# Setup of a tokenizer in one 17-row chain, big loads on a second queue, and four buffers for down weights

**Profiler page.** The page is one execution under the profiler, slowest core; times in us unless marked ns, Lnnn a source line. Parts: engine busy times, 40 slices in busy tenths (PEclk is TensorE's granted clock), DMA queues, the critical chain, the costliest instruction groups (busy, mean ns, idle before and its releaser), DMA issues.

```text
span 1060.2 us, 22719 instructions
## 1 busy us (share of the span) xinstructions
PE 906.2 (85%) x6358; PEld 592.9 (56%) x6359; DVE 702.9 (66%) x1922; ACT 526.7 (50%) x1150; POOL 326.7 (31%) x515
## 2 busy tenths in 40 slices
PE   2499984699999999999999977279999999999950
PEld 1277772556666666666656643246666666666630
DVE  4977754579999999999899864534444444444425
ACT  1477732466666666666667744223333333333320
POOL 0000001213444444444444332313333333333330
PEclk9999996699999999999999997579999999999985
DMA  5222200000111111110111113423333333333339
GB/s 140 80 64 76 79 21 0 1 2 12 31 31 31 31 31 31 30 26 27 29 31 29 28 40 103 139 58 58 61 61 52 60 61 61 55 56 61 61 50 290
DMA packets 68732, 57.96 MB, mean 55 GB/s; under 512 B 25960, under 2 KB 60426, under 8 KB 68699
## 3 DMA queue, kind: packets, MB, share of 16 engines
q1 hardware_dynamic: 45619, 35.07, 12.4%
q0 software_dynamic: 18272, 17.83, 10.1%
q10 hardware_dynamic: 4808, 4.65, 1.3%
HBM read 29.76 MB, written 27.18 MB: 54 GB/s over the span
## 4 chain that ended last, share of the span: by engine, by line
PE 70%; DVE 12%; DMA 6%; issue 4%; ACT 4%; SPq 2%; POOL 1%; DVEq 0%; ACTq 0%; POOLq 0%
PE bank L873 17%; PE bank L888 9%; PE bank L602 4%; PE bank L564 4%; PE bank L710 4%; PE bank L748 3%; PE bank L735 3%; PE bank L732 3%; PE bank L675 3%; PE bank L880 3%; PE bank L706 3%; PE bank L773 2%; DVE pool L1262 2%; PE bank L628 2%; PE bank L791 2%
## 5 line engine op out<-in xcount | busy, mean ns | idle before, releaser
L873 PE MATMUL bank<-WH,pool 128*128 x560 | 190.6, 381 | 1.5 <-DVE pool L1685 1.1
L1698 DVE TENSOR_TENSOR pool<-bank,pool 128x256 f16<-128x256 f32 x140 | 52.9, 420 | 167.3 <-ACT pool L1137 167.3
L1473 DVE TENSOR_REDUCE pool<-bank 125x4 f32<-125x500 f32 x192 | 125.2, 674 | 15.1 <-PE bank L710 9.1
L1854 POOL DMA_INDIRECT h_rows<-pool x70 | 108.9, 1555 | 24.2 <-issue 24.2
L1046 ACT ACTIVATE pool<-bank 125x500 f32<-125x500 f32 x192 | 106.9, 613 | 10.4 <-PE bank L735 9.8
L888 PE MATMUL bank<-pool 128*128 x840 | 105.2, 274 | 2.0 <-DVE pool L1698 1.4
L873 PE MATMUL bank<-WL,pool 128*128 x280 | 106.7, 381 | 0.0
L564 PE MATMUL bank<-pool 128*128 128x256 f16 x768 | 91.6, 277 | 9.0 <-DVE pool L1262 9.0
L888 PEld LDWEIGHTS bank<-pool 128*128 128x128 f16 x840 | 75.8, 97 | 36.3 <-issue 26.1
L1147 ACT ACTIVATE pool<-bank,pool 128x256 f32<-128x256 f32 x70 | 33.2, 474 | 125.6 <-PE bank L888 125.6
L1731 POOL TENSOR_TENSOR gate_p<-mhalf 1x1 f32<-1x1 f32 x134 | 26.4, 197 | 220.1 <-DMA h_rows<-pool 129.5
(11 more groups left out here) (260 smaller groups left out, 1995.5 us busy)
## 6 DMA issues: line engine op xcount, KB each, us to landing
pool<-x_rows SPq DMA_DIRECT2D x70, 128.0 KB, 2.3
pool<-in_L_ffn_Wg SPq DMA_DIRECT2D x16, 256.0 KB, 2.6
pool<-in_L_ffn_Wu SPq DMA_DIRECT2D x16, 256.0 KB, 2.9
pool<-in_L_ffn_Wd SPq DMA_DIRECT2D x8, 512.0 KB, 3.4
h_rows<-pool SPq DMA_DIRECT2D x16, 250.0 KB
pool<-h_rows SPq DMA_DIRECT2D x8, 448.0 KB
out<-pool ACTq DMA_DIRECT2D x8, 448.0 KB
pool<-x_rows SPq DMA_DIRECT2D x70, 6.0 KB, 1.6
```

Source lines behind the costliest of these rows:

```text
L873: last = mm(bank((G, U)[which], (F,)), xp[:, c], flat(wp[:, ds(e, 1), c, F * which:F * (which + 1)]), start=(c == 0 and n == 0), stop=(c = ...
L1473: V.tensor_reduce(heads_, bank(RING[n % 2], (2, 2, T), parts=T), AX.X, ALU.max).then_inc(s["b_s_max"], 1)
L1698: last = V.tensor_tensor(gaTl[:, half], bank((3, 5)[n], (2, 128)), gaTh[:, half], ALU.subtract)
L1854: P.indirect_dma_start(out=h2_rows, out_offset=bass.IndirectOffsetOnAxis(ap=meta[k].bitcast(i32)[:, NE:NE + 1], axis=0), in_=yo[par], in_o ...
```

**Old kernel.**

| | us |
|---|---|
| median of 3 runs | 1056.74 |
| profiled execution, its time | 1061.98 |
| its span | 1060.2 |
| TensorE busy in the span | 906.2 (85%) |
| VectorE busy in the span | 702.9 (66%) |
| ScalarE busy in the span | 526.7 (50%) |

**Computes.**

```python
h = tok(x)                                # xm = [16 samples, 16 ones]
#   hid = silu(xm @ W_h + b_h)            # W_h [32, 1024]
#   h   = hid @ W_o + b_o + xm @ W_r + b_r   # W_o [1024, 256], W_r [32, 256]
h = h + attn(layernorm(h))                # q = x @ Wq.T + bq, and so for k and v; rounded to a small format
n = layernorm(h)
g = clip(n + gqa(rmsnorm(n, ln1)) @ Wo, -100, 100)   # 16 query heads, 4 key heads, causal
f = rmsnorm(g, ln2)
top 2 of 8 experts by softmax(f @ Wr)
moe = sum of weight_e * ((silu(f @ Wg_e) * (f @ Wu_e)) @ Wd_e)   # Wg, Wu [256, 512], Wd [512, 256]
out = h + clip(g + moe, -100, 100)
```

**Patch.**

1. Setup: the first 16 rows of the tokenizer's input weights and the biases lie in one 17-row tile; the column sums are added to its row 17 and the whole tile is split in one chain. The stack has 6 parts of 17 rows. The small rows are loaded first and have a semaphore of their own; W_o and the attention weights are loaded by ScalarE's queue, and so are three of the six stacked parts.
2. TensorE multiplies ones (keep_warm) while it waits. The first output product of a pair waits for one hidden chunk at a time.
3. The attention weights are transposed and split inside pairs 1 to 3, the value bias in pair 4, the block's weights in pairs 5 and 6. The tokenizer's loops are unrolled.
4. Down weights: four buffers, another order of experts, all splits one or two steps earlier. TensorE waits for them after its first two tiles' gate and up products.

The diff, cut; the bodies of setup_value_bias, setup_ffn_high and setup_ffn_low are the lines that stood before the tokenizer's loop.

```diff
@@ -33,11 +33,12 @@
...
-PARTS = 6 * HD
-STACK = PARTS + 3
+ROWS = TOK + 1
+STACK = 6 * ROWS
...
+WARM = 10, 20, 6
...
@@ -198,16 +199,12 @@
...
-        rawW = Hf[:, 0:3 * DC * D].rearrange("p (w c h) -> p w c h", w=3, c=DC)
-        raw0 = Hf[:, 2048:2048 + MID + D]
-        raw1 = Hf[:, 3584:3584 + MID + D]
-        rsum = Hf[:, 5120:5120 + MID + D]
-        rbias = Hf[:, 6400:6400 + MID + 2 * D]
...
-        wraw = [WDf[:, 2 * F * n:2 * F * (n + 1)] for n in range(2)]
...
+        WROW = MID + D
+        raw0, raw1, sp_d = (Hf[0:ROWS, 1024 + WROW * n:1024 + WROW * (n + 1)] for n in range(3))
...
+        wraw = [c1((2 * F,)) for n in range(2)]
+        rawW = c1((3, DC * D)).rearrange("p w (c h) -> p w c h", c=DC)
+        pick = c1((ROWS,))
...
@@ -261,7 +258,9 @@
...
-        DRAW = (t12.rearrange("p t n -> p (t n)")[:, 0:FC * D], qst.bitcast(f32).rearrange("p h d -> p (h d)")[:, 0:FC * D])
+        DRAW = (pool[:, WDW // 2:WDW // 2 + FC * D], pool[:, WDW // 2 + FC * D:WDW // 2 + 2 * FC * D],
+                t12.rearrange("p t n -> p (t n)")[:, 0:FC * D], qst.bitcast(f32).rearrange("p h d -> p (h d)")[:, 0:FC * D])
+        draw = lambda n: DRAW[n if n < 4 else 2 + n % 2]
...
@@ -366,7 +365,7 @@
...
-        DOWN = [*range(2, NE), 0, 1]
+        DOWN = [4, 5, 6, 7, 0, 1, 2, 3]
...
@@ -392,18 +391,16 @@
...
+            sp.dma_start(raw1[0:TOK, 0:MID], tWh[TOK:2 * TOK, :]).then_inc(s["ld_tok"], 16)
+            sp.dma_start(raw1[0:TOK, MID:WROW], tWr[TOK:2 * TOK, :]).then_inc(s["ld_tok"], 16)
...
+            sp.wait_ge(s["setup_rows"], 1)
+            sp.dma_start(raw0[0:TOK, 0:MID], tWh[0:TOK, :]).then_inc(s["ld_tok"], 16)
+            sp.dma_start(raw0[0:TOK, MID:WROW], tWr[0:TOK, :]).then_inc(s["ld_tok"], 16)
+            sp.dma_start(raw0[TOK:ROWS, MID:WROW], row(tbr)).then_inc(s["ld_tok"], 16)
             sp.dma_start(C[:], const).then_inc(s["ld_const"], 16)
-            sp.dma_start(raw0[0:TOK, 0:MID], tWh[0:TOK, :]).then_inc(s["ld_tok"], 16)
...
-            sp.dma_start(rbias[0:1, 0:MID], row(tbh)).then_inc(s["ld_bias"], 16)
...
             sp.dma_start(X[0:T], x.rearrange("b (t p d) -> p (b t) d", t=QT, d=TOK)).then_inc(s["ld_x"], 16)
-            sp.dma_start(WoT[:], tWo.rearrange("(c p) d -> p c d", p=128)).then_inc(s["ld_tok"], 16)
-            for w, a in enumerate((aWq, aWk, aWv)):
-                sp.dma_start(rawW[:, w], a.rearrange("(c p) h -> p c h", p=128)).then_inc(s["ld_attn"], 16)
...
@@ -416,15 +413,11 @@
...
             sp.wait_ge(s["split_rows"], 1)
-            for i, part in enumerate((sp_h, sp_m, sp_l, sp_h, sp_m, sp_h)):
-                sp.dma_start(Wst[TOK * i:TOK * (i + 1), :], part[0:TOK, :]).then_inc(s["stacked"], 16)
-            sp.wait_ge(s["split_bias"], 1)
-            for i, part in enumerate((rp_h, rp_m, rp_l)):
-                sp.dma_start(Wst[PARTS + i:PARTS + i + 1, :], part[0:1, :]).then_inc(s["stacked"], 16)
+            for n, part in ((0, sp_h), (1, sp_m), (2, sp_l)):
+                sp.dma_start(Wst[ROWS * n:ROWS * (n + 1), :], part).then_inc(s["stacked"], 16)
...
-            sp.wait_ge(s["stacked"], 16 * 9)
             for n in range(NE * DC):
...
@@ -456,30 +449,32 @@
             def load_down(n):
                 if n == 0:
                     sp.wait_ge(s["a_h1"], B)
+                if n == 2:
                     sp.wait_ge(s["b_stacks"], B)
                     sp.wait_ge(s["b_vz"], B)
-                if n == 1:
+                if n == 3:
                     sp.wait_ge(s["b_T_ps"], B * STACKS)
-                if n >= 2:
+                if n >= 4:
                     sp.wait_ge(s["d_split"], n - 1)
-                sp.dma_start(DRAW[n % 2].rearrange("p (c d) -> p c d", c=FC),
+                sp.dma_start(draw(n).rearrange("p (c d) -> p c d", c=FC),
...
 
+            load_down(0)
+            load_down(1)
             shift_rows(LAST - 1)
             keep_h2(LAST - 2)
             free_h2(LAST - 2)
-            load_down(0)
-            shift_rows(LAST)
-            load_down(1)
             load_down(2)
             load_down(3)
+            load_down(4)
+            shift_rows(LAST)
             keep_h2(LAST - 1)
-            load_down(4)
-            free_h2(LAST - 1)
             load_down(5)
             load_down(6)
+            free_h2(LAST - 1)
             load_down(7)
             keep_h2(LAST)
+
...
@@ -522,21 +517,27 @@
...
-            pe.wait_ge(s["ld_tok"], 16 * 5)
-            pe.wait_ge(s["setup_consts"], 1)
+            def keep_warm(n):
+                for _ in range(n):
+                    mm(bank(7, (4, 128)), onesb[:], onesb[:].unsqueeze(1).to_broadcast([128, 4, 128]), start=True, stop=True)
+
+            pe.wait_ge(s["setup_ones"], 1)
+            keep_warm(WARM[0])
+            pe.wait_ge(s["setup_rows"], 2)
+            pe.wait_ge(s["ld_tok"], 16 * 7)
...
-                last = mm(bank(i, (512,))[0:1, 0:n], onesf[0:TOK, 0:1], raw1[0:TOK, a:a + n], start=True, stop=True)
-            last.then_inc(s["csum_ps"], 1)
-            pe.wait_ge(s["ld_attn"], 16 * 3)
...
+                mm(bank(i, (512,))[0:ROWS, 0:n], pick[0:ROWS, :], raw1[:, a:a + n], start=True, stop=True).then_inc(s["csum_ps"], 1)
+            keep_warm(WARM[1])
+            def setup_transpose(w):
+                if w == 0:
+                    pe.wait_ge(s["ld_attn"], 16 * 3)
+                else:
+                    pe.wait_ge(s["setup_wt"], w)
...
-                        last = tr(bank(3 + w, (DC, DC, 128))[:, hc, oc], rawW[:, w, oc, 128 * hc:128 * (hc + 1)], ident)
-            last.then_inc(s["setup_wt_ps"], 1)
-            pe.wait_ge(s["setup_wt"], 1)
-            pe.wait_ge(s["split_bias"], 1)
-            pe.wait_ge(s["stacked"], 16 * 9)
+                        last = tr(bank(7, (DC, DC, 128))[:, hc, oc], rawW[:, w, oc, 128 * hc:128 * (hc + 1)], ident)
+                last.then_inc(s["setup_wt_ps"], 1)
 
...
@@ -554,12 +555,12 @@
...
             def tok_out(i, par, q):
-                if q == 0:
-                    pe.wait_ge(s["tok_low"], i * 8 + 8)
                 pe.wait_ge((s["tok_h0"], s["tok_h1"])[q % 2], i * 2 + (q // 2 + 1))
...
                 for m in range(MC):
                     at = 4 * T * m + T * q
+                    if q == 0:
+                        pe.wait_ge(s["tok_low"], i * 8 + (m + 1))
                     for n, (hp, wp) in enumerate(((hid_rows[0:2], WoH), (hid_rows[0:2], WoL), (hid_rows[2:4], WoH))):
...
@@ -572,15 +573,17 @@
...
+                    if q == 1 and i <= 3:
+                        setup_transpose(i - 1)
 
             tok_x(0, 0)
+            keep_warm(WARM[2])
+            pe.wait_ge(s["stacked"], 16 * 6)
...
             pe.wait_ge(s["setup_wo"], 1)
...
+            for i in range(1, NPAIR):
+                tok_both(i, i % 2)
...
@@ -903,11 +907,12 @@
...
             pe.wait_ge(s["w_split"], NE * DC)
-            pe.wait_ge(s["d_split"], NE)
             pe.wait_ge(s["m_maps"], 1)
...
+            pe.wait_ge(s["d_split"], NE)
...
@@ -953,18 +958,20 @@
...
-            act.wait_ge(s["ld_tok"], 16 * 5)
+            act.dma_start(WoT[:], tWo.rearrange("(c p) d -> p c d", p=128)).then_inc(s["ld_wo"], 16)
+            for w, a in enumerate((aWq, aWk, aWv)):
+                act.dma_start(rawW[:, w], a.rearrange("(c p) h -> p c h", p=128)).then_inc(s["ld_attn"], 16)
+            act.wait_ge(s["split_rows"], 1)
+            for n, part in ((3, sp_h), (4, sp_m), (5, sp_h)):
+                act.dma_start(Wst[ROWS * n:ROWS * (n + 1), :], part).then_inc(s["stacked"], 16)
+            act.wait_ge(s["ld_wo"], 16)
             A(flat(WoH), flat(WoT), ACT.Copy, scale=WS).then_inc(s["setup_wo_high"], 1)
             tok_copy_x(0, 0)
             act.wait_ge(s["setup_l2"], 1)
             tok_silu(0, 0)
...
@@ -1080,22 +1087,21 @@
...
-                    A(WDH[:, DOWN[n]].rearrange("p c d -> p (c d)"), DRAW[n % 2],
+                    A(WDH[:, DOWN[n]].rearrange("p c d -> p (c d)"), draw(n),
...
             def step(m1, k0, k1, k2, k3):
...
                 c_copy_cx(k0)
+                d_first_part(k1, 3)
                 b_scale_qkv(k2, 1)
+                d_first_part(k2, 0, 1)
                 a_copy_x(k3)
-                d_first_part(k1, 0)
-                d_first_part(k0, 4)
                 a_bias(k3, 0)
-                d_first_part(k1, 1)
                 a_bias(k3, 1)
-                d_first_part(m1, 7)
                 c_squares(k0)
+                d_first_part(k1, 4)
                 a_copy_values(k3)
                 a_scale_scores(k3)
                 z_exps(k1, 0, 1)
...
+                d_first_part(k1, 5)
...
-                d_first_part(k0, 5, 6)
                 z_exps(k1, 11)
+                d_first_part(k1, 6)
                 z_copy_stack(k2, 0)
                 z_copy_stack(k2, 1)
-                d_first_part(k1, 2)
+                d_first_part(k2, 2)
                 z_copy_context(k1, 1)
+                d_first_part(k1, 7)
                 b_copy_y(k3)
```

(239 more changed lines are left out.)

16 lines of the change are left out of this document (3 added, 13 removed).

**Outcome.** New time over old: 1.0092, so slower.

| | before | after |
|---|---|---|
| median, us | 1059.41 (1056.69 to 1063.16, 7 runs) | 1067.96 (1067.63 to 1070.94, 7 runs) |
| span of the profiled execution, us | 1060.2 | 1066.1 |

The change makes the kernel slower: ratio 1.0092, 95% interval 1.0071 to 1.0114.

A forecast was written before the change was run, and what follows sets the result against it. The prediction held that both changed places stand on the chain of waits, so savings reach the end almost whole: 1056.7 - 15 (setup) - 9 (down weights) = 1033 us, range 1023 to 1045.

The forecast's parts named there:

- the gain of 9 us: Down weights, last steps: four buffers put all splits over a step earlier; net gain 9 us.
- 7 us at the end: Down weights: the last load, ScalarE's copy and VectorE's remainder no longer run in a row before the expert counts; saves 7 us.
- 4 at the earlier load: Down weights: ScalarE no longer stands behind an earlier load of 3.44 us that waits for a buffer; saves 4 us.
- less 2 for added work: Down weights: added VectorE work in a full step costs 2 us.
- a possible next limit: Down weights: the rows' scatter may become the next limit; no size given.
- The setup term of 15 us: Start of the kernel: earlier first SiLU and hidden first output product, less the transposes; net gain 15 us.
- 13 us for an earlier first SiLU: Setup: rows split by 17 us, stacked by 21, first SiLU at 23.5 instead of 36.81; saves 13 us.
- 4.5 for a first output product: Setup: the first output product no longer waits for all eight hidden chunks, its 5.30 us hidden behind SiLUs; saves 4.5 us.
- 3 for the transposes: Tokenizer, bound by TensorE: the transposes, 2.82 us on TensorE, now fall inside it; costs 3 us.
- The other two terms: Setup: 4.5 us saved at the first output product and 3 us lost to transposes inside the tokenizer.
- The prediction's way to a slower result: Loads on two queues collide, TensorE stalls 4 us in each of seven tokenizer rounds, down loads block shifted rows; about 1062 us.

**Why the prediction was wrong.**

The forecast was 1033 us: 15 us gained in the setup and 9 us at the down weights. The kernel took 1067.96 us.

**The main cause: the early splits of the down weights put ScalarE and VectorE in front of loads that could not come yet.** The load of chunk 2 (the third load of down weights) stood in SyncE's queue behind the wait for the scatter of sequence 13. That scatter landed at 629.6 us, the queue issued nothing from 605.14 until then, and the load went out at 629.73; VectorE stood idle 15.15 us at that chunk's remainder, and TensorE 12.6 us for the maxima that VectorE takes next. The load of chunk 7 stood behind the scatter of sequence 14, and TensorE lost 7.0 us more. The stretch from the last projection to the experts grew from 113.4 to 132.5 us. With the old down weights put back and the new setup kept the kernel took 1047.66 us, so this part costs 20.3 us. With two scatter waits moved behind the loads, and nothing else changed, it took 1053.52 us: 14.4 of the 20.3 us go with the queue's order.

**The step that failed** is the gain of 9 us that the prediction put on the down weights: "with four buffers all splits are over a step earlier: 7 us at the end, 4 at the earlier load", less 2 for added work. This part cost 20.3 us instead. The step counted buffers and not what each load has to pass: two of the four are free early (chunks 0 and 1, issued at 602.08), but the third is free only after POOL's value copy of the last sequence, which starts at 623.14 us:

```profile
...
623.14 0.28 POOL L1762 COPY pool<-pool 125x128 f32<-125x128 f32 x1
623.84 1.23 POOL L1824 DMA_INDIRECT x_rows<-pool  x1 [0.42 <-issue]
...
```

That copy (L1762) is followed by the last two scatters of sequence 13 (L1824, the second at 625.38), which the queue waits for on top. The chunk's remainder was written for a place that VectorE reached at 619.1 us (634.29 less the wait of 15.15). So even a free queue would have left a wait: with the waits moved, VectorE still idled 9.54 us there. With ScalarE's copy and VectorE's remainder of chunk 2 moved back a step instead, and the queue left as it was, the 12.6 us went, and the kernel took 1058.20 us. The two edits remove in part the same wait, and no run has both.

**The term of 7 us at the end was about double.** The last load, ScalarE's copy and VectorE's remainder, which stood in a row ahead of the expert counts, took 5.8 us before (677.41 to 683.18). The last load is gone from the place before the counts, as forecast, but from the counts' first step to the experts' load of rows it now takes 13.1 us (688.83 to 701.95) instead of 9.75 (683.18 to 692.93), and TensorE's wait before the experts is only 3.6 us shorter, 16.4 instead of 20.0. The last of the fills (zero rows that SyncE's queue writes into the experts' row buffer) landed 6.37 us after its issue, while the last scatters ran, against 2.63 before. That the scatters cause this is argued and not tested; the prediction named them as a possible next limit.

**The row shift also pays.** The loads of chunks 0 and 1, 1 MB, are issued at 602.08 ahead of the shift of rows at 603.08 on the same queue, and the shift lands 3.80 us after its issue instead of 1.71. With the old loads it took 1.72 again.

**The setup term of 15 us went wrong in its largest part, though the setup did gain.** The prediction added 13 us for an earlier first SiLU, 4.5 for a first output product that waits for one chunk at a time, and took off 3 for the transposes. The first SiLU came only 1.3 us earlier (35.51 instead of 36.81). The rows' split ended at 19.5 us, forecast 17; the stack was forecast for 21 and landed at 33.5. The six copies of 17 rows moved 25 GB/s together at the share of one DMA engine in 16; the prediction had allowed them 4 us in all, and copies of 16 rows had taken 2.0 us each before. With each copy cut in 16 rows and 1 row the first SiLU came at 29.06, the attention stage's first projection started at 152.13 us, 14.1 earlier than before the change, and the kernel took 6.0 us less than the changed one.

The other two terms came out about as forecast: the products behind the first output quarter start at 46.70 instead of 52.67 us, 4.7 more than the SiLU's 1.3, and the transposes took 1.8 us for all three pairs. What TensorE waited for VectorE ahead of the output products of the later pairs, 4.4 of the 9.0 us before, went too; the prediction had not counted that. At the first projection 8.0 us had been gained (166.23 to 158.26). By the whole kernel the new setup with the old down weights gained 12 us, with an interval of 8 to 16, so the forecast sum of 15 was near, but in part by a gain that it did not name.

The prediction's way to a slower result (two queues hold each other up, the unrolled tokenizer stalls, early loads block the row shift; 1062 us) was near in time but not in cause: the tokenizer does not stall (with the new setup alone 1047.66 us, and TensorE's waits ahead of the output products fell to 0.7 us), and of the early loads only 2 us fall on the shift.

**What to carry to other kernels.**

An earlier place for a piece of work is worth something only if all that it waits for is there by then: for each moved load, list the waits that stand ahead of it in its queue and what frees its buffer, and put the time of the latest beside the time at which an in-order engine reaches the consumer. A wait that only gives a semaphore to others (here, that a scatter has landed) does not belong ahead of loads in the same queue: two such waits moved behind the loads gave 14.4 us. Copies between partitions should be cut so that their row count divides well: here 16 + 1 rows in place of 17 gave 6.0 us.

**What the runs showed of the hardware.**

- Six DMAs, each from 17 partitions to 17 partitions, moved 25 GB/s together at 0.06 to 0.07 of the 16 engines; the last of SyncE's three landed 11.8 us after its issue, and with each cut in 16 + 1 rows the first product after them started 6.3 us earlier. The Trainium skill, "DMA: Bandwidth & Descriptors", section "Why a DMA increments its semaphore by 16 and not by 1", says that a DMA is split over the largest number up to 16 that divides the size of the slowest dimension on both sides, which gives one engine for 17 rows and 16 for 16. The trace agrees: one engine's share of 16 is 0.0625.
- Multiplications of ones ahead of the products (10, 20 and 6 of them) did not hold TensorE's clock up to where it was wanted: it idled from 23.1 to 33.5 us behind the stack, the granted clock fell to 0.50 (1.2 GHz) between 26 and 28 us, and the first hidden products ran at that level. What the multiplications gained or cost was not tried by itself. The page's PEclk of the first slices, 9 before and 7 and 6 after, should not be read as a loss: before the change too the first 24 output products took 5.30 us and the 24 that follow at 52.67 us took 2.79, though the granted clock shows 1.00 for both.
